# The order of a load queue in attention, and a wait split in two in the experts' last layers

## The chip, the cores and the metric

The kernel runs on one core of one Trainium2 chip. The metric is the time of one execution on the device in microseconds (us), lower is better. Engines are named as the profile names them: PE (TensorE matmul), PEld (its weight loads), DVE (VectorE), ACT (ScalarE), POOL (GpSimd) and SP (SyncE, which here only issues DMAs).

## The reference, cut to what matters

For x of shape (2, 2048, 256) the reference computes `x + s * silu(f)` from the layer-normed xn. s is a recurrent branch (RWKV-7). f is an attention block followed by a mixture of four experts:

```python
q = _rms(heads(wq), qn_w); k = _rms(heads(wk), kn_w); v = heads(wv)      # 16 heads of 16
attn = softmax(where(causal, q k^T / 4, -inf));  x = x + (attn v) @ wo.T
xf = _rms(x, n2_w).reshape(-1, C)
o0 = _gelu(xf @ e0_up.T) @ e0_down.T
o1 = silu(xf @ e1_w1.T) * (xf @ e1_w2.T) @ e1_down.T
o2 = _gelu(_gelu(_gelu(xf @ e2_l1.T) @ e2_l2.T) @ e2_l3.T) @ e2_l4.T
o3 = _gelu(_gelu(xf @ e3_down.T) @ e3_up.T) @ e3_out.T
moe = wts[:, 0:1] * o0 + wts[:, 1:2] * o1 + wts[:, 2:3] * o2 + wts[:, 3:4] * o3
```

wts keeps each token's two best experts. The kernel computes all four for every token.

## The kernel before

The program has three phases, one after the other: the recurrent branch (which also writes q and k to DRAM), attention, experts. The change touches the second and the third.

**Attention** has eight iterations `it` (4 groups of 4 heads, 2 batches; iteration 1 is batch 1 of the first group). In each, the 2048 queries come in four chunks of 512, and a step is one chunk of queries against 128 keys: 4 + 8 + 12 + 16 = 40 steps, with chunk 1 beginning at step 4, chunk 2 at step 12 and chunk 3 at step 24. A step is two groups of score products (L1263), their exponentials on ACT (L1388) and four sums with the values (L1284). The exponentials are taken against a maximum per query which is found beforehand: PE makes plain scores (L1240, with the causal mask L1245), DVE takes their maxima (L1412), and when a chunk has all its units, PE transposes them (L1232), DVE cuts the negated maximum into two bf16 rows (L1424, L1426; tile `a_mrow`), and SP copies these rows with four DMAs behind the chunk's queries (`load_rows`, L1122), so that the score products subtract them by themselves. `scores` waits for this copy at the first step of a chunk (`s_mload`).

`max_entries` writes out the list of units and transposes, and `plan` gives each one a slot, a step during which PE does it. By its costs the transposes of iteration 0 fall in slots -1, 1, 8 and 20 for chunks 0 to 3. The units of iteration 1 begin in slots 20, 24, 31 and 44 for its chunks 0 to 3, and each chunk's first unit waits for the loads of that chunk.

SP works through one list of events, sorted by a key in steps: `load` of (iteration, chunk) with 24 DMAs of 32 KB (20 or fewer on SP for the first two of iteration 0), `load_rows` at the slot of the transpose + 0.5, `store` of a finished chunk. Each may begin with a wait, and everything behind it in the list then waits too. The loads of iteration 1 have keys of their own, 3 + c, since nothing has to be freed for them. The keys of the events in question, before: rows of chunk 1 at 1.5, loads of iteration 1 at 3, 4, 5 and 6 (the store of chunk 0 between them, at 5.5), rows of chunk 2 at 8.5, store of chunk 1 at 13.5, rows of chunk 3 at 20.5.

**Experts** work on 16 turns of 256 tokens. `STAGES` gives the order of the layers on PE: e2_l1, e0_up, e3_down, **e0_down**, e2_l2, e1_w1, e2_l3, e3_up, **e2_l4**, e1_w2, **e3_out**, **e1_down**; the bold ones are the last layers (func "out"). Numbers are cut into a high and a low fp32r part, and `three_passes` makes three products (high by high, high by low, low by high; all L1714) for each 128 of the inner dimension. The hidden layers are written in blocks of two times 128: ACT evaluates a block (L1821) and writes its high part (L1823), DVE subtracts to get the low part (L1973) and counts it in `s_lo`. For e1_w2 DVE does it all (L1965, L1968, L1973). A hidden layer of 512 has two blocks. A last layer has 2 x 12 products: for each of two groups of 128 tokens (b = 0, 1), four times 128 of the inner dimension, three products each. So the first six products of b = 0 read the first input block only, the other six the second. Before, a stage waits for the last block of its source:

```python
pe.wait_ge(s_lo.sem, s_lo.at(t, cut_no[written[src]] + 1))
```

Of the kernel before, what the change touches and what calls it, by code (L numbers as in the profile page):

```python
# [12 lines left out]
B, T, C = 2, 2048, 256  # L13
# [1025 lines left out]
def attention_phase(nc, io, keep, signal):  # L1039
# [3 lines left out]
    with ctx:  # L1043
# [3 lines left out]
        def sig(name, per, unit=1):  # L1047
            return signal("a_" + name, per, unit)
# [45 lines left out]
        s_div, s_step, s_passed, s_zero = (sig(n, 1).sem for n in ("sums_inverted", "dve_step", "passed", "zero"))  # L1094
# [5 lines left out]
        @block.sync  # L1100
        def _(sp):
            def load(it, c):

                u, b = divmod(it, B)
                tok = slice(512 * c, 512 * c + 512)
                if u:
                    sp.wait_ge(s_pv, (it - B) * NS + FIRST_STEP[3] + 4 * c + 4)
                for to, n, parts in ((ka[b][:, :, :, tok], "k", PARTS_K), (qa[b][:, :, c, :, :], "q", PARTS_Q)):
                    for r, k in enumerate(parts):
                        src = io[n + "_dram"][k, b, u * 64:u * 64 + 64, tok].rearrange("(i y d) t -> y d i t", y=2, d=AD)  # L1110
                        for y in range(1 if it == 0 and c < 2 else 2):
                            at_row = 64 * y + AD * (r % MAIN)
                            sp.dma_start(to[at_row:at_row + AD, r // MAIN, :, :], src[y]).then_inc(s_load[b][c], 16)

            def load_rows(it, c):

                b = it % B
                sp.wait_ge(s_red, t_place[it, c] + 1)
                for k in range(2):
                    for y in range(2):  # L1120
                        at_row = 64 * y + 2 * AD + k
                        sp.dma_start(qa[b][at_row:at_row + 1, 1, c, :, :].rearrange("o h (q t) -> o (h q) t", t=128),  # L1122
                                     mrow[8 * y:8 * y + 8, c, k, :]).then_inc(s_mload[b][c], 16)

            def store(it, c):
                u, b = divmod(it, B)
                sp.wait_ge(s_o, it * QC + c + 1)
                final = (it, c) == (ITS - 1, QC - 1)
                sp.dma_start(io["o_dram"][b, u * 128:u * 128 + 128, 512 * c:512 * c + 512],
                             keep["o_last"][:, :] if final else o_sb[:, c, :]  # L1130
                             ).then_inc(keep["s_ostore_last"].sem if final else s_ostore[c], 16)

            def load_expert(it, c):

                sp.wait_ge(s_vst[1], HG)
                sp.dma_start(wo[:, :, :], io["wo"]).then_inc(s_wo_in, 16)
                sp.wait_ge(s_ostore[0], 16 * ITS)
                load_attention_tile(sp, io, ao, asum, 0, s_in)
                sp.dma_start(gate_w[:, :, :], io["gate_w"]).then_inc(s_gate_in, 16)
                for i, (n, p) in enumerate(pieces_of(MIDDLE)):  # L1140
                    sp.dma_start(places[i], io[n].rearrange("p k c -> p (k c)")[:, p:p + CUT]).then_inc(keep["s_piece"][i].sem, 16)

            def load_next_tile(it, c):

                sp.wait_ge(s_wo.sem, 1)
                load_attention_tile(sp, io, ao, asum, 1, s_in)

            events = []
            for it in range(ITS):
                for c in range(QC):  # L1150
                    freed = (it - B) * NS + FIRST_STEP[3] + 4 * c + 4
                    events.append((freed if it >= B else (-10, -9, -0.4, 1)[c] if it == 0 else 3 + c, 0, it, c))
                    events.append((slot[t_place[it, c]] + 0.5, 1, it, c))
                    events.append((it * NS + FIRST_STEP[c] + 4 * c + 5.5, 2, it, c))
            events += [(END - 28, 3, ITS - 1, 0), (PROJECT + 2.5, 4, ITS - 1, 0)]
            for _, kind, it, c in sorted(events):
                (load, load_rows, store, load_expert, load_next_tile)[kind](it, c)
            for c in range(QC):
                sp.wait_ge(s_ostore[c], 16 * (ITS if c < QC - 1 else ITS - 1))
# [332 lines left out]
def pieces_of(names):  # L1492

    return [(n, c) for n in names for c in range(0, 128 * WIDE[n][0] * WIDE[n][1], CUT)]
# [64 lines left out]
def expert_phase(nc, io, keep, signal):  # L1559
# [7 lines left out]
    with ctx:  # L1567
# [3 lines left out]
        def sig(name, per, unit=1):  # L1571
            return signal("e_" + name, per, unit)
# [46 lines left out]
        cut_no = {n: m for m, n in enumerate(cuts)}  # L1619
        s_hi = sig("hidden_hi", sum(STAGES[BLOCKS[n][0]][3] == "Gelu" for n in cuts))  # L1620
        s_lo = sig("hidden_lo", len(cuts))
# [4 lines left out]
        s_passed = sig("passed", 1).sem  # L1626
# [49 lines left out]
        def _(pe):  # L1676
# [30 lines left out]
                                  gate_w[:, h, :], start=(h == 0), stop=(h == 1))  # L1707
                last.then_inc(s_gate.sem, 1)

            def three_passes(out, a_hi, a_lo, b_hi, b_lo, ins):  # L1710

                products = [(a(k), b(k)) for k in range(ins) for a, b in ((a_hi, b_hi), (a_hi, b_lo), (a_lo, b_hi))]
                for n, (a, b) in enumerate(products):
                    last = mm(out, a, b, start=(n == 0), stop=(n == len(products) - 1))  # L1714
                return last

            def turn(t, more):
                downs = 0
                written = {}
                for i, (name, src, dst, func) in enumerate(STAGES):  # L1720
                    ins, outs = WIDE[name]
                    if src == "xf":
                        pe.wait_ge(s_xhi.sem, s_xhi.at(t, 0))
                    else:
                        pe.wait_ge(s_lo.sem, s_lo.at(t, cut_no[written[src]] + 1))

                    if name in MIDDLE:
                        pe.wait_ge(s_piece_lo.sem, len(middle))
                    if name in LATE:
                        pe.wait_ge(s_cut.sem, LATE.index(name) + 1)  # L1730
                    wh, wl = w_hi[name], w_lo[name]
                    if func == "out":
                        downs += 1
                        if downs > 2:
                            pe.wait_ge(s_sum.sem, s_sum.at(t, downs - 2))
                        else:
                            pe.wait_ge(s_sum.sem, s_sum.at(t, downs + 2, back=1))
                        for b in range(B):
                            tok = slice(ETT * b, ETT * b + ETT)
                            last = three_passes(ps[:, 6 + downs % 2, C * b:C * b + C],  # L1740
                                                lambda k: hi[src][:, k, tok], lambda k: lo[src][:, k, tok],
                                                lambda k: wh[:, k, :], lambda k: wl[:, k, :], ins)
                        last.then_inc(s_down.sem, s_down.up())
                    for o in range(0, outs if func != "out" else 0, 2):
                        n = first_block[i] + o // 2
                        if n >= 3:
                            who, m = took[n - 3]
                            pe.wait_ge(by[who].sem, by[who].at(t, m))
                        else:
                            who, m = took[len(took) - 3 + n]  # L1750
                            pe.wait_ge(by[who].sem, by[who].at(t, m, back=1))
                        for j in range(2):
                            cols = slice(128 * (o + j), 128 * (o + j) + 128)
                            last = three_passes(ps[:, n % 3, ECOLS * j:ECOLS * j + ECOLS],
                                                lambda k: wh[:, k, cols], lambda k: wl[:, k, cols],
                                                lambda k: hi[src][:, k, :], lambda k: lo[src][:, k, :], ins)
                        last.then_inc(s_hid.sem, s_hid.up())
                        written[dst] = n
                    if more and name == "e1_w1":
                        project(t)  # L1760
                    if more and name == "e2_l3":
                        sum_and_transpose(t)
                    if more and name == "e1_w2":
                        logits(t)
                for q in (s_hid, s_down):
                    q.restart()

            with pe.Fori(0, ENT - 1) as t:
                turn(t, True)
            turn(ENT - 1, False)  # L1770

        @block.scalar
# [357 lines left out]
```

## Time and profile before

| | us |
|---|---|
| median of 3 runs (lowest, highest) | 2668.37 (2666.5, 2670.92) |
| the profiled execution, its own time | 2667.8 |
| its span, first to last instruction | 2666.1 |
| attention, from its first instruction | 1073.5 |
| experts, from their first product | 1956.2 |

PE is busy 91% of the span, DVE 72%, ACT 48%, POOL 7%. Over the span these shares say little, as each phase has limits of its own; the rows further down are taken stage by stage. A line of the timeline gives start, length, engine, line, operation and, in brackets, the idle time of the engine before it with what ended that idle time. The profile models the end of a matmul: the length shown for a product is longer than the distance to the next one.

### The profile page before, as it was taken

How to read it: one execution, taken by the hardware profiler on the slowest of the kernel's cores; microseconds unless marked ns; L12 is line 12 of the kernel's file. 1: busy time of each engine (PE TensorE's matmuls, PEld its weight loads, DVE VectorE, ACT ScalarE, POOL GpSimd, SP SyncE). 2: the span in 40 equal slices, each digit the busy share in tenths (PEclk: the TensorE clock that was granted, in tenths of full speed). 3: DMA queues.
4: the chain of work that ended last, by engine and by line, in shares of the span. 5: the costliest groups of instructions: out<-in, count | busy, mean ns of one | idle time of the engine just before them, and what ended most of it. 6: DMA issues, size and time to landing. Idle time of an engine off the chain costs nothing. (4 is left out here: it accounts for less than half of the span.)

```text
span 2666.1 us, 70926 instructions
## 1 busy us (share of the span) xinstructions
PE 2432.5 (91%) x28128; PEld 1758.1 (66%) x28128; DVE 1927.0 (72%) x3789; ACT 1279.9 (48%) x1940; POOL 189.0 (7%) x362
## 2 busy tenths in 40 slices
PE   5999989888998897669999999999999999999998
PEld 4777777777777776223334334334379999999998
DVE  6877777777777774568898888898656565555554
ACT  3333333334333331136676666776764554545454
POOL 0000000000000000303011011111350000000000
PEclk9999999999999998689999999999999999999999
DMA  2001000000000000212121121120220101010100
GB/s 77 14 26 26 22 22 22 22 22 22 22 22 24 22 19 15 64 44 56 35 56 40 35 57 38 36 57 10 78 66 20 40 20 39 20 39 20 39 22 26
DMA packets 144250, 90.51 MB, mean 34 GB/s; under 512 B 74688, under 2 KB 136768, under 8 KB 143872
## 3 DMA queue, kind: packets, MB, share of 16 engines
q1 hardware_dynamic: 141008, 79.92, 10.9%
q0 software_dynamic: 1840, 6.03, 0.7%
q8 instruction: 211, 3.46, 0.5%
q10 hardware_dynamic: 1152, 0.79, 0.1%
q14 instruction: 39, 0.32, 0.0%
HBM read 57.02 MB, written 29.36 MB: 32 GB/s over the span
## 5 line engine op out<-in xcount | busy, mean ns | idle before, releaser
L1412 DVE TENSOR_REDUCE a_mx<-ps 128x1 f32<-128x512 f32 (+3 forms) x1152 | 688.8, 655 | 122.9 <-PE ps L1240 63.0
L1388 ACT ACTIVATE a_pt<-ps 128x1024 f32<-128x1024 f32 (+3 forms) x640 | 540.1, 896 | 326.8 <-PE ps L1263 326.2
L1284 PE MATMUL ps<-a_pt,a_v_st 128*32 128x512 f32 (+3 forms) x2560 | 304.1, 547 | 1.1 <-POOL a_pt L1198 1.0
L1973 DVE TENSOR_TENSOR e_h_lo<-v_all,e_h_hi 128x512 fp32r<-128x512 f32 x208 | 152.1, 731 | 175.8 <-ACT e_h_hi L1823 174.6
L1263 PE MATMUL ps<-arena 64*128 64x512 bf16 (+7 forms) x1280 | 199.5, 356 | 35.7 <-DMA arena<-a_mrow 24.6
L1240 PE MATMUL ps<-arena 64*128 64x512 bf16 (+3 forms) x640 | 198.1, 366 | 18.4 <-DMA arena<-q_scratch 11.3
L1263 PE MATMUL ps<-a_qa,a_ka 64*128 64x512 bf16 (+7 forms) x1280 | 186.1, 348 | 12.7 <-ACT a_pt L1388 10.9
L1240 PE MATMUL ps<-a_ka,a_qa 64*128 64x512 bf16 (+3 forms) x640 | 185.1, 348 | 2.4 <-DVE a_mx L1412 1.1
L1821 ACT ACTIVATE v_all<-ps 128x512 f32<-128x512 f32 x176 | 104.8, 596 | 144.8 <-PE ps L1714 144.7
L1240 PEld LDWEIGHTS ps<-arena 64*128 64x128 bf16 x640 | 58.7, 96 | 162.2 <-DVE a_mx L1412 129.8
L1198 POOL TENSOR_SCALAR_AFFINE_SELECT a_pt<-a_pt 128x256 f32<-128x256 f32 x256 | 103.2, 409 | 711.0 <-ACT a_pt L1388 708.7
L1240 PEld LDWEIGHTS ps<-a_ka,a_qa 64*128 64x128 bf16 x640 | 57.4, 94 | 142.8 <-DVE a_mx L1412 122.9
L1263 PEld LDWEIGHTS ps<-arena 34*128 34x128 bf16 (+1 forms) x1280 | 69.4, 95 | 81.1 <-ACT a_pt L1388 21.4
L1245 PE MATMUL ps<-a_masks 64*128 64x128 bf16 x1024 | 121.0, 220 | 0.0
L456 PE MATMUL r_ps<-r_inv,r_am 64*64 64x64 f32 x2560 | 93.4, 223 | 28.7 <-DVE r_inv L881 24.2
L456 PEld LDWEIGHTS r_ps<-r_inv,r_am 64*64 64x64 f32 x2560 | 83.4, 137 | 52.6 <-issue 52.6
L1823 ACT ACTIVATE e_h_hi<-v_all 128x512 fp32r<-128x512 f32 x176 | 111.4, 633 | 5.6
L1263 PEld LDWEIGHTS ps<-a_qa,a_ka 64*128 64x128 bf16 (+1 forms) x1280 | 64.5, 94 | 67.7 <-ACT a_pt L1388 33.1
L1245 PEld LDWEIGHTS ps<-a_masks 64*128 64x128 bf16 x1024 | 87.6, 96 | 27.7 <-issue 2.3
L1284 PEld LDWEIGHTS ps<-a_pt,a_v_st 128*32 128x32 f32 x2560 | 50.7, 108 | 78.0 <-issue 63.1
L456 PE MATMUL r_ps<-r_invT,r_zz 64*64 64x64 f32 x2560 | 94.7, 226 | 0.9 <-DVE r_zz L899 0.9
L456 PEld LDWEIGHTS r_ps<-r_zz,r_invT 64*64 64x64 f32 x2048 | 72.0, 145 | 33.5 <-issue 33.5
(338 smaller groups left out, 5696.2 us busy)
## 6 DMA issues: line engine op xcount, KB each, us to landing
v_all<-o_scratch SPq DMA_DIRECT2D x256, 32.0 KB
o_scratch<-a_o_sb SPq DMA_DIRECT2D x31, 256.0 KB, 2.5
q_scratch<-r_q_part SPq DMA_DIRECT2D x192, 32.0 KB, 1.5
k_scratch<-r_k_part SPq DMA_DIRECT2D x192, 32.0 KB, 1.5
a_ka<-k_scratch SPq DMA_DIRECT2D x192, 32.0 KB, 1.8
a_qa<-q_scratch SPq DMA_DIRECT2D x192, 32.0 KB, 1.8
arena<-k_scratch SPq DMA_DIRECT2D x180, 32.0 KB, 1.9
arena<-q_scratch SPq DMA_DIRECT2D x180, 32.0 KB, 1.8
```

The costliest lines, as they stand in the source:

```text
L456: last = mm(ps[q, bk, 64 * p:64 * p + 64], left[q, p, :], right[q, p, :], start=True, stop=True)
L1198: nc.gpsimd.affine_select(strip, strip, [[0, 2], [1, 128]], ALU.is_ge, 0.0, base=0, channel_multiplier=-1).then_inc(s_cut[x], 1)
L1240: last = mm(out[:, width * i:width * i + width], qa[b][rows, 0, qc, h0 // 2 + i, 128 * (qt % 4):128 * (qt % 4) + 128], ka[b][rows, 0, h0 / ...
L1245: last = mm(out[:, width * i + width - 128:width * i + width], cb16[rows, 0, half, :], cb16[rows, 1, half, :], start=False, stop=half == 1 ...
L1263: last = mm(sc[x][:, y, off:512], ka[b][rows, part, x, 128 * j:128 * j + 128], qa[b][rows, part, qc, x, off:512], start=part == 0, stop=pa ...
L1284: last = mm(po[32 * h:32 * h + 32, off:512], v_st[b][:, j, h, :], pt[h // 2][g % 2][:, h % 2, off:512], start=(j == 0), stop=(j == 4 * qc ...
L1388: nc.scalar.activation(pt[x][g % 2][:, :, off:512], sc[x][:, :, off:512], ACT.Exp).then_inc(s_p[x], 1)
L1412: ve.tensor_reduce(mx[:, place_of(h0):place_of(h0) + heads, qt, kc], pm[:, k % RING, 0:heads * width].rearrange("p (h w) -> p h w", h=head ...
L1821: f(tmp[m % 2][:, :, :], two, ACT.Gelu).then_inc(by["A"].sem, by["A"].up())
L1823: f(hi[dst][:, o:o + 2, :], tmp[m % 2][:, :, :], ACT.Copy).then_inc(s_hi.sem, s_hi.up())
L1973: ve.tensor_tensor(lo[dst][:, o:o + 2, :], tmp[m % 2][:, :, :], hi[dst][:, o:o + 2, :], ALU.subtract).then_inc(s_lo.sem, s_lo.up())
```

## The change

Two edits. In attention, the keys of iteration 1's loads become 10, 10.1, 10.2 and 22. The list on SP is then: rows of chunk 1 (1.5), store of chunk 0 (5.5), rows of chunk 2 (8.5), loads of iteration 1 for chunks 0 to 2, store of chunk 1 (13.5), rows of chunk 3 (20.5), load of iteration 1 for chunk 3.

In the experts, the four last layers wait at their start for the first input block only, followed by an increment of a semaphore that nobody waits for, and `three_passes` calls `ahead` in front of its seventh product (n == 6) for b = 0, which waits for the second block. `written` now keeps a list of both blocks. The other stages wait as before.

```diff
-                    events.append((freed if it >= B else (-10, -9, -0.4, 1)[c] if it == 0 else 3 + c, 0, it, c))
+                    events.append((freed if it >= B else (-10, -9, -0.4, 1)[c] if it == 0 else (10, 10.1, 10.2, 22)[c], 0, it, c))
...
-            def three_passes(out, a_hi, a_lo, b_hi, b_lo, ins):
+            def three_passes(out, a_hi, a_lo, b_hi, b_lo, ins, ahead=None):
...
                 for n, (a, b) in enumerate(products):
+                    if ahead and n == 6:
+                        ahead()
                     last = mm(out, a, b, start=(n == 0), stop=(n == len(products) - 1))
...
                     if src == "xf":
                         pe.wait_ge(s_xhi.sem, s_xhi.at(t, 0))
+                    elif func != "out":
+                        pe.wait_ge(s_lo.sem, s_lo.at(t, cut_no[written[src][-1]] + 1))
                     else:
-                        pe.wait_ge(s_lo.sem, s_lo.at(t, cut_no[written[src]] + 1))
+                        pe.wait_ge(s_lo.sem, s_lo.at(t, cut_no[written[src][0]] + 1))
+                        pe.sem_inc(s_passed, 1)
...
-                                                lambda k: wh[:, k, :], lambda k: wl[:, k, :], ins)
+                                                lambda k: wh[:, k, :], lambda k: wl[:, k, :], ins,
+                                                ahead=(lambda: pe.wait_ge(s_lo.sem, s_lo.at(t, cut_no[written[src][1]] + 1)))
+                                                if b == 0 else None)
...
-                        written[dst] = n
+                        written[dst] = written[dst] + [n] if o else [n]
```

## Rows read from the trace of the kernel before

**Rows 1.** Waits of PE, 1073 to 1250 us: total us, times, longest.

```profile
PE ps L1263 <- DMA arena<-a_mrow: 23.7, 3, 17.9
```

**Rows 2.** Timeline of SP: start, length of the issuing, what was issued.

```profile
1119.99 5.56 SPq L1113 DMA_DIRECT2D a_ka<-k_scratch  x12
...
1143.25 7.14 SPq L1113 DMA_DIRECT2D a_ka<-k_scratch  x12
...
1156.03 0.42 SPq L1129 DMA_DIRECT2D o_scratch<-a_o_sb  x1
...
1167.69 2.71 SPq L1122 DMA_DIRECT2D arena<-a_mrow  x4
...
1209.32 2.67 SPq L1122 DMA_DIRECT2D arena<-a_mrow  x4
```

**Rows 3.** Timeline of DVE: the rows of maxima of chunks 2 and 3.

```profile
1149.55 0.28 DVE L1426 SCALAR_TENSOR_TENSOR a_mrow<-ps,a_mrow 16x128 bf16<-16x128 f32 x1
...
1209.01 0.28 DVE L1426 SCALAR_TENSOR_TENSOR a_mrow<-ps,a_mrow 16x128 bf16<-16x128 f32 x1
```

**Rows 4.** Timeline of PE around the first steps of chunks 2 and 3.

```profile
1171.48 1.46 PE L1263 MATMUL ps<-arena 64*128 64x512 bf16 x5 [17.93 <-DMA arena<-a_mrow]
...
1182.17 1.07 PE L1284 MATMUL ps<-a_pt,a_v_st 128*32 128x512 f32 x8
...
1195.71 1.06 PE L1284 MATMUL ps<-a_pt,a_v_st 128*32 128x512 f32 x8
...
1213.08 1.04 PE L1263 MATMUL ps<-arena 64*128 64x512 bf16 x8 [0.44 <-DMA arena<-a_mrow]
```

**Rows 5.** Stretches: busy us of PE, PEld, DVE, ACT, POOL; PE clock; DMA share, GB/s.

```profile
1171.48:1180.00 8.52, 8.28 (x42) 1.93 (x44) 4.05 (x7) 4.48 (x5) 0.00 (x0) 0.50 0.08 31
1180.00:1200.00 20.00, 18.14 (x139) 6.03 (x139) 19.95 (x34) 11.63 (x12) 0.00 (x0) 1.00 0.00 1
```

**Rows 6.** Waits of PE in the expert turns, 2000 to 2660 us.

```profile
PE ps L1714 <- DVE e_h_lo L1973: 14.2, 30, 0.7
```

**Rows 7.** Timeline of PE: start of e0_down, of e1_down twice, of e2_l4.

```profile
2097.83 1.60 PE L1714 MATMUL ps<-arena 128*128 128x256 f32 x12
2100.15 0.38 PE L1714 MATMUL ps<-e_e_down_hi,e_h_hi 128*128 128x256 f32 x1 [0.72 <-DVE e_h_lo L1973]
...
2132.66 0.28 PE L1714 MATMUL ps<-e_e_out_hi,e_h_lo 128*128 128x256 f32 x1
2133.14 0.38 PE L1714 MATMUL ps<-e_e_down_hi,e_h_hi 128*128 128x256 f32 x1 [0.20 <-DVE e_h_lo L1973]
2133.36 0.28 PE L1714 MATMUL ps<-e_e_down_lo,e_h_hi 128*128 128x256 f32 x1
...
2001.06 0.38 PE L1714 MATMUL ps<-e_e_down_hi,e_h_hi 128*128 128x256 f32 x1 [0.67 <-DVE e_h_lo L1973]
...
2123.20 0.28 PE L1714 MATMUL ps<-e_h_hi,e_e_up_lo 128*128 128x256 f32 x1
2123.32 0.28 PE L1714 MATMUL ps<-e_e_l_hi,e_h_hi 128*128 128x256 f32 x1
```

**Rows 8.** Timeline of DVE: low parts of e0_up's two blocks, of e1_w2's two.

```profile
2097.89 0.69 DVE L1973 TENSOR_TENSOR e_h_lo<-v_all,e_h_hi 128x512 fp32r<-128x512 f32 x1 [0.75 <-ACT e_h_hi L1823]
2099.33 0.69 DVE L1973 TENSOR_TENSOR e_h_lo<-v_all,e_h_hi 128x512 fp32r<-128x512 f32 x1 [0.75 <-ACT e_h_hi L1823]
...
2130.53 0.69 DVE L1973 TENSOR_TENSOR e_h_lo<-v_all,e_h_hi 128x512 fp32r<-128x512 f32 x1
...
2132.32 0.69 DVE L1973 TENSOR_TENSOR e_h_lo<-v_all,e_h_hi 128x512 fp32r<-128x512 f32 x1
```

**Rows 9.** Timeline of ACT: first, second and fourth Gelu of a turn.

```profile
2093.92 0.60 ACT L1821 ACTIVATE v_all<-ps 128x512 f32<-128x512 f32 x1
...
2095.15 0.60 ACT L1821 ACTIVATE v_all<-ps 128x512 f32<-128x512 f32 x1
...
2098.03 0.60 ACT L1821 ACTIVATE v_all<-ps 128x512 f32<-128x512 f32 x1 [0.18 <-PE ps L1714]
```

## The prediction

> **What bounds the kernel now.** I read the waits of PE first, stage by stage, because PE is busy through most of the span and its waits are what an edit of waits and queues can give back. In the first steps of attention one wait stands out: the score products waited three times for `a_mrow`, 23.7 us together, and 17.9 of it at once [rows 1]. The timeline of PE places it: PE starts chunk 2's first score products at 1171.48 after 17.93 us of nothing [rows 4]. Next I asked who was late. DVE finished chunk 2's rows at 1149.55 + 0.28 = 1149.83 [rows 3]; SP issued their copy only at 1167.69 [rows 2]. Between 1119.99 and there SP was issuing the loads of iteration 1, 96 DMAs, with the store of chunk 0 between them at 1156.03 [rows 2]. So the rows lay ready for 17.9 us behind loads that nobody needed yet. PE pays again afterwards: its granted clock is 0.50, that is 1.2 GHz, for the 8.52 us behind the wait and 1.00, that is 2.4 GHz, in the next 20 us [rows 5].
>
> The experts read differently. PE waits 30 times in 2000 to 2660 us, each time for a low part from DVE [rows 6]. That is turn 0's e1_down, the e0_down of turns 1 to 15 and the e1_down of turns 1 to 14; e2_l4 and e3_out never wait, nor does the last e1_down. The lengths given there are too short, since the profile models the end of a product; I measure by starts instead. The products of one stream start 0.12 apart (2123.20 and 2123.32) [rows 7].
>
> **First edit, the wait.** Nothing is added or removed: 96 DMAs change their place in SP's list. Behind the rows of chunk 1 SP finds the store of chunk 0, whose data are long there, and then waits for chunk 2's rows as it should. The four copies start at 1149.86 instead of 1167.69. From SP's start to PE's start took 1171.48 - 1167.69 = 3.79 us [rows 2, 4], so PE may start at 1153.65. It was free at 1171.48 - 17.93 = 1153.55. Gain: 1171.48 - 1153.65 = 17.8 us. DVE was idle in that wait too, for its units come from PE, so the whole pipeline moves and not PE alone.
>
> **First edit, the clock.** From the first score product to the fourth set of sums with the values, at 1182.17, PE took 10.7 us [rows 4]. At full clock four steps took 1195.71 - 1182.17 = 13.5 us, 3.4 each [rows 4]; these steps hold DVE at 19.95 of 20 us [rows 5], so they are bound by the maxima. The same stretch is two such steps and some 1.2 us up to the first sums (half of the 2.24 us that lay between the score products and these sums at half clock, an estimate), 8.0 us. Gain 2.7 us; the bounds are 0, if the clock falls anyway, and 8.52/2 = 4.3, if all in the stretch scaled with the clock. I take 2.7 since DVE's rate, not PE's, ends those steps.
> The Trainium skill ("TensorE: Matmul & The Clock Gate", section "HAM oscillation") puts the cost of a throttled stretch at its length times one half, which here would be the 4.3 us, and the sum 1.6 us lower. The clock that falls in the wait agrees with it; the DVE busy share speaks against the full half.
>
> **First edit, what is late next.** The loads of iteration 1 now follow the rows: SP starts them at 1149.86 + 2.7 = 1152.6. The first 72 took 1156.03 - 1119.99 = 36.0 us, so they end at 1188.6, and the store of chunk 1 at 1189.0. The rows of chunk 3 were ready at 1209.01 + 0.28 = 1209.29 [rows 3]; 20.5 us earlier is 1188.8. SP is then 0.2 us late for them, and as PE waited already 0.44 us for that copy [rows 4] this is paid: +0.2 us. The bounds come from SP's rows: groups of 12 took 5.56 to 7.14 us [rows 2], that is 33.4 to 42.8 for 72, nothing or 7.0 us late. Iteration 1's own users have room: the first unit of its chunk 0 is in slot 20, after 1180, and its load has landed by about 1167; chunk 1's load is issued by 1177 for slot 24, chunk 2's by 1189 for slot 31. Chunk 3's load is issued in some 12 us behind the rows of chunk 3, by 1204, for slot 44, some 80 us later. The rows of iteration 1's chunk 0 can be 4 us late behind it; no one reads them before step 40. The DMAs cost the engines nothing visible: before, they ran beside full steps too.
>
> **Second edit, e0_down.** Its predecessor e3_down is one stream of 12 products from 2097.83, so its last starts at 2099.15 and e0_down could start at 2099.27. It starts at 2100.15 [rows 7], just behind the low part of e0_up's second block, 2099.33 + 0.69 = 2100.02. The first block's was there at 2097.89 + 0.69 = 2098.58 [rows 8]. The six products that need only the first block fit: 2099.27 + 6 x 0.12 = 2099.99, and the seventh takes the place at 2100.15 that the first had. Gain 0.72 us in each of 16 turns: 11.5 us.
>
> **Second edit, e1_down.** e3_out's last product starts at 2132.66, e1_down's first at 2133.14 and the second at 2133.36, 0.22 behind it instead of 0.12 [rows 7]. Stall: 0.36 + 0.10 = 0.46. The first block is there at 2130.53 + 0.69 = 2131.22, the second at 2132.32 + 0.69 = 2133.01 [rows 8], before the seventh product at 2132.78 + 0.72 = 2133.50. So all 0.46 goes. But the shift reaches the next turn's Gelus, which begin behind the gate's exponential and not behind PE: they start 1.23 apart (2093.92, 2095.15), so the fourth can start at 2095.15 + 2.46 = 2097.61, against 2098.03 - 0.46 = 2097.57 if it followed PE [rows 9]. Lost: 0.04. Gain 0.42 in 14 turns, 5.9 us. In turn 0 PE was idle 0.67 us before e1_down [rows 7] by modelled ends, 0.8 by starts; there the gain is the six products, 0.7. The last turn gives none.
> Everything else in a turn hangs on PE's products and moves with them: 11.5 + 5.9 + 0.7 = 18.1 us.
>
> **Second edit, what it adds.** Per turn four increments on PE and four waits inside a stage. At e2_l4 and e3_out both waits are met long before. The nearest row is e2_l4's start, where PE passes three waits that are met and the next product starts after 0.12 as ever [rows 7]; so I take 0. The other bound is that each wait inside a stage breaks the stream like one that was not met, 0.10 us (0.22 for 0.12): at three stages (e0_down pays it already) x 16, 4.8 us; doubled if the increment costs as much, 9.6.
> The Trainium skill (the same page, section "Step-by-step: what each phase is for") says PE loads the next weights during a running product, pulling these loads ahead. By that a wait between products speaks against this edit, as it keeps the loads behind it back; the 0.22 us is what such a break costs here.
>
> **Sum** against the profiled execution: 2667.8 - 17.8 - 2.7 + 0.2 - 18.1 = 2629.4. The median is 0.6 above that execution, so 2630.
>
> **The rivals.**
> (a) The clock gives the full half of its low stretch, 1.6 us more: 2628.
> (b) SP is 7 us late with the rows of chunk 3, because the loads go at the slowest rate seen: 2637. Against it: the 36.0 us for all six groups of 12 hold only one of 7.14.
> (c) Waits inside a stage break PE's stream where they are met, 4.8 us: 2635.
> (d) The second edit gives nothing, its breaks eating its 18.1 us (0.28 us for each of 64 last layers): 2648. Rows 7 speak against so high a price.
> (e) The first edit only moves the stall: iteration 1's units, or another wait on SP, hold PE up for the same 20 us. That needs a load landing 20 us later than worked out: 2650.
> (f) Slower: the wait inside a stage stops PE's sequencer for long whether met or not. It decides from 38.4/64 = 0.60 us for each last layer; at 0.9 the kernel takes 2668 + 64 x 0.3 = 2687. The only price the trace has for a break is 0.10.
>
> **How the numbers follow.** Chances: the forecast 0.58, (a) 0.05, (b) 0.10, (c) 0.10, (d) 0.07, (e) 0.05, (d) and (e) together, which is no change, 0.02, (f) 0.03. Predicted time 2630. The range 2625 to 2641 holds the forecast with its bounds (clock -1.6 to +2.7, waits up to +9.6), (a), (b) and (c), together 0.83. About 0.2%, 5.3 us, is what a measurement of this kernel can tell from no change. Faster than that are all cases but the last two: 0.95; same 0.02; slower 0.03.
>
> **What would show it.** In the new trace: no wait of PE for `a_mrow` above 1 us behind the one at attention's start and the one at chunk 1, PE clock 1.00 in the 20 us behind chunk 2's first score products, SP issuing chunk 2's rows within 0.3 us of DVE, and chunk 3's first score product about 20 us earlier, at 1192.6, still with a wait below 1 us. In the experts: a turn 0.72 + 0.42 = 1.14 us shorter, six products of e0_down ahead of a short gap, and no gap before e1_down. The prediction is wrong if a wait of several us for `a_mrow`, or for a load of iteration 1, stands at steps 20 to 31, or if gaps appear ahead of the seventh product of e2_l4 or e3_out.

## The result, and the profile after

| | before | after |
|---|---|---|
| median, us | 2669.64 | 2629.47 (4 runs, 2622.65 to 2631.85) |
| profiled execution, own time / span | 2667.8 / 2666.1 | 2622.65 / 2620.9 |
| mean PE clock of that execution | 0.967 | 0.978 |

The ratio is 0.9856, with a 95% interval of 0.9835 to 0.9877: faster by 33 to 44 us, clear of the scatter though less than 2%. (One further execution of the kernel before, at 2800.83, was disturbed; it is in its median of four but not in the ratio.) The forecast was 2630.

The two profiled spans differ by 45.1 us, more than the medians. So I cut each span at marks that both kernels have: attention's first instruction, the first score products of chunks 2 and 3 of iteration 0, and the experts' first product.

| stretch, us | before | after | difference | predicted |
|---|---|---|---|---|
| recurrent branch (code not touched) | 1073.52 | 1061.59 | -11.9 | 0 |
| attention's start to chunk 2 | 97.96 | 80.23 | -17.7 | -17.8 |
| chunk 2 to chunk 3 | 41.60 | 38.94 | -2.7 | -2.7 + 0.2 |
| chunk 3 to experts | 743.08 | 750.49 | +7.4 | 0 |
| experts | 709.90 | 689.69 | -20.2 | -18.1 |

The two stretches of the first edit came out as worked out, the experts gave 2 us more, and two stretches that should have stood still moved. The experiments below try each edit alone and ask why these two moved.

First the chain of SP and DVE in iteration 0. The first fence is SP's timeline after, the second DVE's (the rows of maxima of chunks 2 and 3 of iteration 0, then chunk 2 of iteration 1), the third PE's.

```profile
1138.05 2.68 SPq L1122 DMA_DIRECT2D arena<-a_mrow  x4
1140.78 5.56 SPq L1113 DMA_DIRECT2D a_ka<-k_scratch  x12
...
1176.51 0.42 SPq L1129 DMA_DIRECT2D o_scratch<-a_o_sb  x1
1176.97 2.70 SPq L1122 DMA_DIRECT2D arena<-a_mrow  x4
...
1242.01 5.55 SPq L1113 DMA_DIRECT2D arena<-q_scratch  x12
1247.60 0.42 SPq L1129 DMA_DIRECT2D o_scratch<-a_o_sb  x1
1248.07 2.69 SPq L1122 DMA_DIRECT2D a_qa<-a_mrow  x4
```

```profile
1137.74 0.28 DVE L1426 SCALAR_TENSOR_TENSOR a_mrow<-ps,a_mrow 16x128 bf16<-16x128 f32 x1
1176.35 0.28 DVE L1426 SCALAR_TENSOR_TENSOR a_mrow<-ps,a_mrow 16x128 bf16<-16x128 f32 x1
...
1237.21 0.28 DVE L1426 SCALAR_TENSOR_TENSOR a_mrow<-ps,a_mrow 16x128 bf16<-16x128 f32 x1
```

```profile
1141.82 0.82 PE L1263 MATMUL ps<-arena 64*128 64x512 bf16 x5
...
1180.76 1.05 PE L1263 MATMUL ps<-arena 64*128 64x512 bf16 x8 [0.78 <-DMA arena<-a_mrow]
...
1251.87 0.61 PE L1263 MATMUL ps<-a_qa,a_ka 64*128 64x512 bf16 x4 [1.94 <-DMA a_qa<-a_mrow]
...
1658.91 0.82 PE L1263 MATMUL ps<-a_qa,a_ka 64*128 64x512 bf16 x5 [2.78 <-DMA a_qa<-a_mrow]
```

Chunk 2's rows end on DVE at 1138.02 and SP issues them 0.03 us later, where it had been 17.9 late [rows 2, 3]. PE begins the chunk at 1141.82, 3.77 us behind SP (3.79 was used), and its line carries no bracket: the wait of 17.93 [rows 4] is gone. The loads follow from 1140.78 to 1176.51, 35.7 us where 36.0 was taken; then the store, and chunk 3's rows 0.34 us behind DVE (1176.63 to 1176.97). PE's wait there is 0.78 where it was 0.44. So the margin that the prediction called 0.2 us late is 0.3.

The last two lines of PE lie in iterations 1 and 5. There the prediction's sign "no wait above 1 us" is not met. At 1251.87 the rows had been ready since 1237.49 and were issued at 1248.07, 10.6 us late, behind loads of iteration 2. The prediction followed SP no further than the rows of iteration 1's chunk 0. The kernel before has this too; its waits behind chunk 3 came to 1.9 us in all, after's to 6.3.

The clock, in stretches (columns as in rows 5): chunk 2's start now runs at full clock, 1.00, that is 2.4 GHz, where the 8.52 us behind the wait had 0.50 [rows 5]. Behind the wait of 1.94 us it falls again, to 0.60 and 0.55, and behind the one of 2.78 us to 0.60 and 0.54.

```profile
1141.50:1150.00 8.50, 7.20 (x61) 2.08 (x60) 7.84 (x14) 6.25 (x7) 0.09 (x1) 1.00 0.27 69
1150.00:1170.00 20.00, 18.53 (x156) 6.71 (x149) 19.10 (x33) 10.61 (x11) 0.00 (x0) 1.00 0.27 68
1252.76:1256.76 4.00, 3.83 (x27) 0.92 (x27) 2.09 (x4) 3.79 (x5) 0.00 (x0) 0.60 0.19 70
1256.76:1260.76 4.00, 4.00 (x24) 0.77 (x16) 2.53 (x4) 1.29 (x2) 0.00 (x0) 0.55 0.00 0
...
1658.91:1662.91 4.00, 3.76 (x25) 1.01 (x27) 1.81 (x3) 2.81 (x4) 0.00 (x0) 0.60 0.24 90
1662.91:1666.91 4.00, 4.00 (x22) 0.76 (x20) 1.88 (x4) 1.67 (x2) 0.00 (x0) 0.54 0.09 34
```

In the experts, PE's timeline of one turn: the end of e3_out with the start of e1_down, then e0_down.

```profile
2059.54 0.28 PE L1716 MATMUL ps<-e_e_out_hi,e_h_lo 128*128 128x256 f32 x1
2059.66 0.28 PE L1716 MATMUL ps<-e_e_down_hi,e_h_hi 128*128 128x256 f32 x1
2059.78 0.28 PE L1716 MATMUL ps<-e_e_down_lo,e_h_hi 128*128 128x256 f32 x1
...
2069.73 0.28 PE L1716 MATMUL ps<-e_e_down_hi,e_h_hi 128*128 128x256 f32 x1
...
2070.32 0.28 PE L1716 MATMUL ps<-e_e_down_hi,e_h_lo 128*128 128x256 f32 x1
2070.53 0.39 PE L1716 MATMUL ps<-e_e_down_hi,e_h_hi 128*128 128x256 f32 x1
2070.75 0.28 PE L1716 MATMUL ps<-e_e_down_lo,e_h_hi 128*128 128x256 f32 x1
```

e1_down follows e3_out after 0.12, with no gap. At e0_down six products run, and the seventh starts 0.21 behind the sixth and 0.22 ahead of the eighth: of the old stall 0.09 + 0.10 = 0.19 is left. Nor does the prediction's other sign of being wrong appear: in all 16 turns each product of e2_l4 and e3_out from the second to the 24th, the seventh too, starts 0.12 behind the one ahead of it. The trace lists no wait of PE between 1955 and 2620 us, where it had listed 30 [rows 6]; the 0.19 hides behind the modelled ends. In the chain that ends last, the same piece of two turns shows a turn of 42.79 us:

```profile
2056.86 24.64 PE ps L1716 x204
...
2099.65 24.63 PE ps L1716 x204
```

The chain of the kernel before, at pieces one turn apart, gives 44.02:

```profile
2032.55 8.60 PE ps L1714 x72
...
2076.57 8.60 PE ps L1714 x72
```

### The profile page after: what moved, and what is told of

The parts are those of the page before. It is cut to its first block and busy times, and to the rows that moved or that the text cites. A ratio compares the mean times of both kernels' runs of the same rounds, so it can differ in the third digit from the quotient of the medians.

```text
span 2620.9 us, 70945 instructions
## 1 busy us (share of the span) xinstructions
PE 2411.6 (92%) x28128; PEld 1743.3 (67%) x28128; DVE 1925.4 (73%) x3789; ACT 1276.5 (49%) x1940; POOL 189.2 (7%) x362
## 5 line engine op out<-in xcount | busy, mean ns | idle before, releaser
L1716 PE MATMUL ps<-e_h_hi,arena 128*128 128x256 f32 x512 | 93.4, 281 | 0.0
```

## The experiments

The same stages for every profile. The second column is the recurrent branch, which no kernel changes. The late waits are those for `a_mrow` behind chunk 3's start; times are us.

| kernel | recurrent | to chunk 2 | to chunk 3 | chunk 3 to experts | experts | late waits |
|---|---|---|---|---|---|---|
| before | 1073.5 | 97.96 | 139.56 | 743.1 | 709.9 | 1.9 |
| after | 1061.6 | 80.23 | 119.17 | 750.5 | 689.7 | 6.3 |
| loads_only | 1076.1 | 82.47 | 121.10 | 743.8 | 709.5 | 4.1 |
| waits_only | 1074.9 | 98.74 | 138.69 | 744.3 | 690.2 | 3.4 |
| changed_again | 1079.8 | 79.99 | 118.91 | 744.0 | 690.3 | 4.3 |
| loads_before_chunk3 | 1069.0 | 80.39 | 130.65 | 748.2 | 690.4 | 4.0 |
| met_waits | 1081.7 | 82.67 | 121.92 | 748.0 | 690.2 | 4.7 |
| wait_then_more | 1074.4 | 82.25 | 121.45 | 743.2 | 691.5 | 3.5 |
| last_load_later | 1075.1 | 82.32 | 121.79 | 741.5 | 689.1 | 0 |
| last_load_again | 1072.1 | 80.28 | 119.87 | 741.3 | 690.2 | 0 |
| combined | 1076.3 | 80.15 | 119.35 | 739.1 | 687.5 | 0 |
| alternating | 1080.7 | 82.20 | 121.38 | 739.2 | 687.0 | 0 |

**Each edit alone, and the change again** (one chip; before 2667.02, 11 runs). `loads_only` is the kernel before with the new keys; `waits_only` is the changed kernel with the old ones; `changed_again` is the changed kernel.

```diff
# waits_only, against the changed kernel
- ... else (10, 10.1, 10.2, 22)[c], 0, it, c))
+ ... else 3 + c, 0, it, c))
```

> The first edit alone. Theory: it is worth what the steps up to chunk 3 show, 17.7 us of wait and 2.7 us of clock, less what comes back later in attention. If the 7.4 us lost behind chunk 3 in the changed kernel's trace belong to this edit (the loads of iteration 1 now run into those of iteration 2, so that the rows of later chunks wait on SP), the kernel is 13 us faster than before, and its trace shows waits for a_mrow of some 7 us in sum behind chunk 3's first step. Rival: those 7.4 us are chance of that one execution (clock, pace of SP); then 20 us faster, and such waits of 2 to 3 us in sum as in the kernel before.

> The second edit alone. Theory: the two stalls of a turn shrink from 0.98 and 0.46 us to 0.19 and 0, so a turn takes 42.8 us instead of 44.03 and the kernel is 20 us faster; the 17.9 us wait for a_mrow stands as before. Rival, the working of the prediction: 0.72 and 0.42 a turn, 18 us. A second rival: part of the gain needs the first edit, and it is below 15.

> The changed kernel once more, on the same chip as the three others. Theory: 38 to 40 us faster than before, the sum of the two edits alone; waits for a_mrow behind chunk 3 again 5 to 9 us in sum if they belong to the first edit. Rival: they were chance, and are 2 to 3 us as in the kernel before. The time of the recurrent branch, in which nothing is changed, should differ by several us from the other trace of the same kernel, with the granted clock, if the 11.9 us found there are chance.

Measured: loads_only 2652.19, ratio 0.9938 [0.9919, 0.9958]; waits_only 2651.0, 0.9938 [0.9917, 0.9959]; changed_again 2633.1, 0.9872 [0.985, 0.9893]. The worked-out gains of 20.3, 18.1 and 38.4 us lie inside these intervals (11.2 to 21.6, 10.9 to 22.1, 28.5 to 40.0), toward their upper ends. By stages the edits are separate: loads_only shortens only the way to chunk 3 (-18.5 us), waits_only only the experts (-19.7 us), where chunk 2 keeps its wait:

```profile
1173.66 1.03 PE L1263 MATMUL ps<-arena 64*128 64x512 bf16 x4 [16.50 <-DMA arena<-a_mrow]
```

So neither edit gives nothing: rival (d) falls, and so does (e), by which the whole stall would only have moved. Behind chunk 3 loads_only loses 0.7 us, not the 7.4 that the changed kernel's first trace had lost there. loads_only gave less than 20.4 at its place because PE was later there: 82.47 us after attention's start, where five kernels with the new keys reach chunk 2 in 80.0 to 80.4 and the other five in 82.2 to 82.7. The kernels with the old keys show the same two values once the wait is taken off (97.96 - 17.93 = 80.03; 98.74 - 16.50 = 82.24), so it is no effect of the change. It goes with the clock: 40 to 60 us into attention the stretches of after, then of loads_only, read

```profile
1101.59:1111.59 10.00, 7.55 (x47) 2.20 (x51) 7.40 (x16) 1.79 (x3) 0.82 (x2) 0.76 0.12 34
1111.59:1121.59 10.00, 8.57 (x50) 2.08 (x53) 8.73 (x15) 5.39 (x6) 0.00 (x0) 0.84 0.08 28
```

```profile
1116.13:1126.13 10.00, 8.66 (x44) 2.39 (x44) 7.14 (x15) 1.11 (x3) 0.81 (x2) 0.55 0.17 38
1126.13:1136.13 10.00, 9.34 (x48) 2.06 (x44) 7.17 (x12) 5.57 (x7) 0.00 (x0) 0.59 0.08 28
```

The same work stands at 0.76 and 0.84 in one execution and at 0.55 and 0.59 in the other. So it is in all twelve profiles: the six that reach chunk 2 at 80.0 to 80.4 us (before's wait taken off) read 0.74 to 0.76 and 0.84 there, the six others 0.50 to 0.55 and 0.58 to 0.61.

**The margin at chunk 3.** `loads_before_chunk3` puts the fourth load of iteration 1 ahead of chunk 3's rows as well.

```diff
- (10, 10.1, 10.2, 22)[c]
+ (10, 10.1, 10.2, 10.3)[c]
```

> The changed kernel with all four loads of iteration 1 behind chunk 2's rows but ahead of chunk 3's (keys 10 to 10.3). It tests the step that SP is only just free in time for chunk 3's rows. Theory: 24 more DMAs, 11 to 13 us of issuing, go past them, so PE waits for a_mrow at chunk 3's first step 11 to 13 us instead of 0.8, and chunk 3 starts that much later, with a low clock behind the wait. Rival: SP has several us in hand there, and the wait is 8 us or less.

2640.0 in its one run. On DVE chunk 3's rows end at 1183.87 + 0.28 = 1184.15; SP, whose loads end at 1195.22, issues them at 1195.82, 11.7 us late, and PE waits:

```profile
1199.61 1.89 PE L1263 MATMUL ps<-arena 64*128 64x512 bf16 x8 [12.10 <-DMA arena<-a_mrow]
```

Chunk 3 comes 130.65 us into attention where after has 119.17, 11.5 later. So SP has no slack at that place, and the key 22 of the last load is worth these 11.5 us. Rival (b) has the right mechanism, but in the changed kernel the loads went at the rate that the forecast took.

**The price of waits inside a last layer.** `met_waits` puts six waits that are met, not one, into the stream of e2_l4 and e3_out: 160 more over the kernel. `wait_then_more` puts an increment and one more met wait behind each wait at the seventh product.

```diff
# met_waits
- if ahead and n == 6:
+ if ahead and (n == 6 or n > 6 and often):
# wait_then_more
      ahead()
+     pe.sem_inc(s_passed, 1)
+     pe.wait_ge(s_cut.sem, 1)
```

> The changed kernel with the wait for the second block in front of each of the products 7 to 12 of e2_l4 and e3_out instead of the seventh alone: 5 more waits a stage that are met, 160 over the 16 turns. Theory: a met wait costs PE's stream nothing, products stay 0.12 us apart, and the experts take 690 us as in the changed kernel. Rival (the price of a break, 0.10 each): 16 us more, 706. [...]

> The changed kernel with an increment and one more met wait between the wait inside a stage and the seventh product, as a stage's start has them behind its wait. Theory: the 0.13 us from DVE's end to PE's product at e0_down's start in the kernel before, against 0.06 in the changed kernel at the seventh product, is what the sequencer does behind the wait; then the seventh product starts about 0.13 us behind DVE's end, a turn takes 0.07 us more (42.86) and the experts 1 us more. Rival: the latency does not depend on what stands between; no difference.

One run each: 2643.49 and 2632.25. The first is late for reasons outside the experts: its profiled span is 8.8 us longer than changed_again's, of which 1.9 lie in the recurrent branch and 7.0 in attention, and neither was edited. Its experts take 690.2 us, as with changed_again (690.3), and its chain has the same turn, two of them 85.59 us apart:

```profile
2077.62 24.64 PE ps L1716 x204
...
2163.21 24.64 PE ps L1716 x204
```

(a line like them, at 2120.41, lies in the middle). In e2_l4 and e3_out the products with a wait ahead of each still start 0.12 apart. So a met wait costs nothing that shows; rivals (c) and (f), which rest on its price, fall. Of wait_then_more PE's and DVE's timelines at e0_down:

```profile
2079.12 0.28 PE L1718 MATMUL ps<-e_e_down_hi,e_h_lo 128*128 128x256 f32 x1
2079.43 0.36 PE L1718 MATMUL ps<-e_e_down_hi,e_h_hi 128*128 128x256 f32 x1
2079.63 0.28 PE L1718 MATMUL ps<-e_e_down_lo,e_h_hi 128*128 128x256 f32 x1
```

```profile
2078.59 0.69 DVE L1982 TENSOR_TENSOR e_h_lo<-v_all,e_h_hi 128x512 fp32r<-128x512 f32 x1 [0.67 <-ACT e_h_hi L1832]
```

The low part is ready at 2079.28 and the seventh product starts 0.15 later. In the changed kernel it was 0.06:

```profile
2069.78 0.69 DVE L1980 TENSOR_TENSOR e_h_lo<-v_all,e_h_hi 128x512 fp32r<-128x512 f32 x1 [0.67 <-ACT e_h_hi L1830]
```

2069.78 + 0.69 = 2070.47, product at 2070.53. Before it was 0.13 [rows 7, 8]. What stands between an unmet wait and the product is thus paid when the wait ends (here 0.09 us, the turn 42.85 for 42.79); where the wait is met it is not.

**The waits in later iterations.** `last_load_later` moves the load of the last chunk, in iterations 2 to 7, six steps back in SP's list; `last_load_again` is the same kernel on another chip.

```diff
- events.append((freed if it >= B else ...
+ events.append((freed + (6 if c == 3 else 0) if it >= B else ...
```

> The changed kernel, with the load of each later iteration's chunk 3 moved behind the rows of the preceding iteration's chunk 2 in SP's list (key 6 higher). Theory: in every iteration SP is busy with loads when chunk 2's rows are ready, so that PE waits for them or nearly so; with the last load behind them these waits (7.1 us in sum behind the start of chunk 3 in the changed kernel's trace) and the clock dips behind them go: 4 to 8 us faster than the changed kernel, waits for a_mrow behind chunk 3 below 1 us in sum. Rival: the rows have room enough as a rule and the waits were chance: no difference beyond 2 us.

> The changed kernel with the last load moved alone, once more, beside the alternating one on the same chip. Theory: experts 689 to 690 us, from chunk 3's first step to the experts 739 to 742 us with no wait for a_mrow, 40 us faster than before. Rival: the missing waits of the first execution were chance; then 744 to 750 us.

last_load_later: 2626.55, 0.9845 [0.9823, 0.9867], against 0.9872 for changed_again on the same chip; last_load_again: 2623.1, 0.984 [0.9816, 0.9863]. The intervals overlap with the changed kernel's, so the times alone don't settle it. The traces do at the place itself. In last_load_again SP's rows of iteration 1's chunk 2 and DVE's are

```profile
1250.92 2.69 SPq L1122 DMA_DIRECT2D a_qa<-a_mrow  x4
```

```profile
1250.62 0.28 DVE L1426 SCALAR_TENSOR_TENSOR a_mrow<-ps,a_mrow 16x128 bf16<-16x128 f32 x1
```

0.02 us apart where after had 10.6. No wait for `a_mrow` is left behind chunk 3 in any of the four kernels with this edit, and they take 739.1 to 741.5 us from chunk 3 to the experts; the six others with the new keys take 743.2 to 750.5, the two with the old ones 743.1 and 744.3. The 2 us between the four are no effect of an edit: in the two slower ones PE had waited 1.31 and 1.43 us at chunk 3's start, and its clock was 0.50 to 0.70 in the 8 us behind; in the two others it had waited 1.04 and 1.01 us and lost nothing there.

**Both groups of tokens on the first block.** e0_down still waits 0.19 us, because six products are 0.72 us long. `combined` does the first input block for both groups of tokens (12 products), then the second, beside the edit of last_load_later and a small move of iteration 0's last load (key 1.6 for 1). `alternating` is the same without that move, and with one start mark (`start`, by which a product opens a new sum) for each bank of PSUM, the memory in which the sums are kept.

```diff
- for b in range(B):
-     last = three_passes(..., ahead=... if b == 0 else None)
+ for half in range(2):
+     if half:
+         pe.wait_ge(s_lo.sem, s_lo.at(t, cut_no[written[src][1]] + 1))
+     for b in range(B):
+         for k in (2 * half, 2 * half + 1):
+             for p, (x, w) in enumerate(((hi, wh), (hi, wl), (lo, wh))):
+                 last = mm(..., start=(k == 0 and p == 0), ...)
# alternating: start=(b == 0 and k == 0 and p == 0)
```

> Everything that paid, and two more: the last load of each later iteration behind chunk 2's rows, iteration 0's load of chunk 3 behind chunk 1's rows, and last layers that take the first six products of both token groups ahead of the wait for the second block, so that 12 products cover e0_down's second block. Theory: e0_down's remaining 0.19 us a turn goes, a turn takes 42.6 us and the experts 686.5; chunk 1's rows are copied at once and its first step comes 1 to 2 us earlier; no wait for a_mrow behind chunk 1; in all 45 us faster than the kernel before and some 5 faster than with the last load moved alone. Rival: moving iteration 0's load of chunk 3 makes its first units late in slot 8, which gives the 2 us back, and the order of products changes nothing: as with the last load moved alone, 40 us.

> The changed kernel with the last load of each later iteration behind chunk 2's rows and with the alternating order of products in the last layers, where now only the very first product of a bank (token group 0) opens the accumulation. The kernel called combined opened it once for each group, and there the second opening falsified the sums of the first group, so its output was not the reference's. Theory: the opening mark costs no time, a turn takes 42.6 us again, the experts 687, and the kernel is 42 us faster than before, 2 to 3 faster than with the last load moved alone. Rival: the turn is 42.8 again and the two kernels are equal.

In combined each of the two sums that share a bank opens with a start mark while the other is still open, and its output is not the reference's; only its time is read: 2624.8, 0.9848 [0.9826, 0.9869], some 40 us faster and not the 45 of its expectation. The move of the load gave nothing: chunk 1 begins 47.58 us into attention, as in after (47.63) and changed_again (47.51). alternating: 2622.16, 0.9832 [0.9807, 0.9857], the lowest of the study; beside last_load_again on its chip (0.984) the difference is within the intervals. Its experts take 687.0 us, 3.2 less than last_load_again's, and its chain shows a turn of 42.60, the 0.19 us less that was left at e0_down:

```profile
2082.58 8.55 PE ps L1716 x72
...
2125.18 8.55 PE ps L1716 x72
```

## Why the prediction was right, and where it was not

**First edit, the wait and the clock.** Both terms hold at their place: 17.7 for 17.8, and for the stretch up to chunk 3 2.7 for 2.5. The working called the sums at 1182.17 the fourth set; they are the third behind the first score product, which is what its two steps and the way to the first set need. The first line below is that third set in after, the second in waits_only, which waits as before did:

```profile
1149.50 1.06 PE L1284 MATMUL ps<-a_pt,a_v_st 128*32 128x512 f32 x8
...
1182.71 1.06 PE L1284 MATMUL ps<-a_pt,a_v_st 128*32 128x512 f32 x8
```

After takes 1149.50 - 1141.82 = 7.7 us for the stretch that was worked out at 8.0 and took 10.7 before, so the clock gave 3.0 and the later rows took 0.3 back. But waits_only takes 1182.71 - 1173.66 = 9.05, for there the clock was back some 4 us behind the wait and not 8.5:

```profile
1173.66:1177.66 4.00, 4.00 (x24) 1.05 (x24) 1.38 (x2) 2.06 (x3) 0.00 (x0) 0.50 0.00 0
1177.66:1181.66 4.00, 3.65 (x28) 1.05 (x26) 3.70 (x7) 3.02 (x4) 0.00 (x0) 0.99 0.17 66
```

Against that execution the term would be 1.4. So its mechanism holds, and its size belongs to the one trace from which it was read. The clock did not give its full half, rival (a). The Trainium skill's rule ("TensorE: Matmul & The Clock Gate", section "HAM oscillation"), length times one half, would have made 4.3; the trace has 3.0, and DVE was busy for 19.10 of 20 us in the faster steps.

**First edit, what is late next.** 0.3 us for 0.2, and loads_before_chunk3 shows what stands behind that margin. What the step missed is that SP is late with chunk 2's rows in iterations 1 to 6 as well, with either order: in iteration 1 by 10.6 us after, and by 9.7 before (ready at 1269.81, issued at 1279.53); there PE mostly has other work for that long. With the new keys the waits there sum to 3.5 to 6.3 us, with the old ones to 1.9 and 3.4, so perhaps 2 us come back there. The +7.4 us of the first trace can be placed. PE's waits for these rows are 4.4 us longer than before's. The steps from chunk 2 to chunk 3 take 2.3 us more in iteration 1 and again in iteration 5, where the clock was low behind the two longest waits (33.75 us for 31.48, and 33.56 for 31.31); changed_again, with 1.00 there, loses nothing. And before lost 1.6 us of its own in iteration 7, with 0.66 from 1917.96 to 1921.96 where after has 1.00. 4.4 + 2.3 + 2.3 - 1.6 = 7.4; the same kernel again shows +0.9.

**Second edit.** The mechanism held and the size was 2 us too small, in the terms e0_down and e1_down, and by some 0.6 us in turn 0: a turn is 1.23 us shorter where 1.14 was worked out. At e0_down 0.79 went instead of 0.72, because the seventh product follows its wait after 0.06 and not after the 0.13 that the first product had needed; wait_then_more brings the longer latency back. At e1_down all 0.46 went, not 0.42. The step expected the next turn's fourth Gelu to be held up by Gelus 1.23 us apart [rows 9]; after, ACT's timeline reads

```profile
2064.83 0.60 ACT L1828 ACTIVATE v_all<-ps 128x512 f32<-128x512 f32 x1
...
2066.00 0.58 ACT L1828 ACTIVATE v_all<-ps 128x512 f32<-128x512 f32 x1
...
2067.15 0.58 ACT L1828 ACTIVATE v_all<-ps 128x512 f32<-128x512 f32 x1
...
2068.49 0.60 ACT L1828 ACTIVATE v_all<-ps 128x512 f32<-128x512 f32 x1
```

The first three are 1.15 to 1.17 apart, and the fourth is not held up by them.

**What it adds.** Zero, the value that was taken: met_waits has 160 waits more at no cost. The Trainium skill's rule that PE pulls weight loads ahead ("TensorE: Matmul & The Clock Gate", section "Step-by-step: what each phase is for") had been read as speaking against the edit. A break of the stream shows only behind a wait that is not met: the second product came 0.22 behind the first at e1_down before [rows 7], and e0_down's eighth comes 0.22 behind its seventh now. That it is held-back weight loads which make this 0.22 is not shown by any run.

**The sum.** That 2629.47 lies on 2630 is partly luck. The change run again gave 2633.1, the experts gave 2 us more than worked out and the waits in later iterations took about as much back, and each execution carries several us of clock that have nothing to do with the change (below).

## What to carry to other kernels

Sort a queue by when its data are needed, not by when its slots come free: here a move of DMAs within one list gave half the gain, and what stands just ahead of a transfer that somebody waits for decides, and so the whole list has to be followed, not its first pass alone. Let a product wait for the part of its input that it reads; met waits between products cost nothing here, and only the code between an unmet wait and its product did. Compare two kernels by stages that begin at the same instruction, and run the same kernel again, before a difference of spans is explained.

## What the runs showed of the hardware

The recurrent branch is the same code in all twelve profiles, and took 1061.6 to 1081.7 us, 20 us apart, with a mean clock between 0.95 and 0.98. Whole branch of before, of after and of changed_again:

```profile
0.00:1073.52 1073.52, 931.81 (x15104) 778.03 (x15104) 789.89 (x1652) 368.89 (x721) 0.20 (x4) 0.96 0.10 25
```

```profile
0.00:1061.59 1061.59, 915.90 (x15104) 765.48 (x15104) 789.89 (x1652) 368.64 (x721) 0.21 (x5) 0.98 0.10 25
```

```profile
0.00:1079.78 1079.78, 936.23 (x15104) 781.60 (x15104) 789.95 (x1652) 368.35 (x721) 0.20 (x4) 0.95 0.10 25
```

The counts on PE, DVE and ACT agree and DVE's busy time too, to 0.06 us; PE's busy time and its clock do not. What makes the clock fall in one execution and not in another was not found. The length of PE's wait alone does not decide it: at iteration 5's chunk 2 a wait of 1.65 us had 0.58 in the 4 us behind it (waits_only), and one of 1.74 us had 1.00 (changed_again).

With two start marks in a PSUM bank, the second while the first sum was still open, the values were wrong (combined); with one mark for the bank, at its first product, both sums kept their values (alternating). The two kernels also differ in the key of one load, so the mark is the likely cause and not one that was tried alone.
